# Attention row sums: the last adds of the diagonal tiles moved from GpSimd to VectorE

## The chip, the cores and the metric

One core of one Trainium2 chip runs the whole kernel. The metric is device time in microseconds (us) of one execution, and lower is better. Engines are named as in the profile: PE is TensorE, PEld its weight loads, DVE is VectorE, ACT is ScalarE, POOL is GpSimd, SP is SyncE. All times in rows are microseconds from the start of the profiled span, and "ns" is written where it is meant.

## What is computed

The program is one model layer with four residual parts; only the first, a segment attention, is touched. Its core, for 2 batches x 16 heads, 2048 tokens, head size 16 and segments of 64 tokens, is:

```python
scores = jnp.einsum('bnhd,bmhd->bhnm', q, k) / jnp.sqrt(jnp.float32(Dh))
scores = jnp.where(causal, scores, neg)
att_t = jax.nn.softmax(scores_t, axis=-1)            # own and previous segment only
out_t = jnp.einsum('bhnm,bmhd->bhnd', att_t, v).reshape(b, H, r, seg, Dh)
att = jax.nn.softmax(scores, axis=-1)                # the whole causal row
awc = att.reshape(b, H, r, seg, L) * jnp.exp(index_decays)[None, :, None, :, None]
pcs = awc.sum(axis=-2)                               # column sums by segment
...
kv = jnp.einsum('bhrs,bshd,bshe->brhde', w, k, v)    # w: a decayed scan of pcs, normalised
```

So each row of scores needs a softmax over all its causal columns, and for that the sum of the row's exponentials. A row tile of 128 tokens has its exponentials in pieces: the diagonal tile (128 columns) and up to two chunks of up to 1024 columns to the left of it. Each piece is taken against its own row minimum of negated scores, and the pieces are joined afterwards.

## The kernel before

`phase_attend` (from line 348) runs the attention stage. It walks over 32 heads (batch x head). The 16 row tiles of a head are grouped in four quads of four tiles, `QUADS = [(i, 7 - i, 8 + i, NT - 1 - i) for i in range(NQ)]`, so 128 quads g in all; quad r of a head is g % 4.

A quad's work is a list of units. Unit 0 is the window of the four tiles (the 64 columns before the diagonal tile and the diagonal tile itself, 192 columns each); units 1, 2, ... are the chunks to the left (four of them in quad 0 of a head, six in the others). A unit goes through three engines in turn: PE writes the scores to one of three PSUM buffers S (`window` line 757, `scores` line 776), DVE takes the row minima (`window_minima` line 673, `minima` line 681), ACT takes the exponentials (`window_exps` line 597, `exps` line 609). For chunks ACT accumulates the row sums as it goes, into rs[..., 1] and rs[..., 2]. For the diagonal tiles, whose exponentials lie in the tile Tt, the row sum rs[..., 0] is made by POOL in `diag_sums` (line 539): 64 columns are added to the other 64, then 32 to 32, and so on down to one, for the four tiles of the quad at once. That is seven additions, each behind a semaphore of the one before.

What follows in a quad: DVE takes the minimum over the pieces (`tops`, line 688); POOL takes differences to it (`differences`, line 512); ACT makes factors of them (`factors`, line 618); POOL multiplies them with rs and adds them up (`weights`, line 518, which waits for the factors by s_f and for rs by s_ds); DVE takes the reciprocal of that total (`inverses`, line 693); POOL scales and spreads the weights into c2, which the PE column sums (`sums`, line 830) of that quad use. Beside that, PE transposes the window tiles into the PSUM tile M, DVE copies M to TTs (`keep_transposed`, line 697), PE multiplies TTs with the values (`values`, line 809), DVE scales that to the output (`outputs`, line 703).

The order on each engine is written out by hand, and every engine works its queue in order:

- DVE (from line 727), for each g: window_minima(g+1); minima(g+1, 1); minima(g+1, 2); keep_transposed(g); minima(g+1, 3); inverses(g); outputs(g); the other minima of g+1; tops(g+1).
- POOL (from line 568), for each g: weights(g); then, in three of the four quads of a head, products of keys and values for a head's K^T V (5, 5 or 6 tiles of 128x256, `products`, line 553); then differences(g+1) and diag_sums(g+1). The products come between weights and differences after quad 3, quad 0 and quad 1 (from the second head on for the last two), and not after quad 2.
- ACT (from line 640): window_exps(g+1), exps(g+1, 1), factors(g), exps(g+1, 2), ...
- PE (from line 890), for each g: window(g+1), sums(g-1, tile 0), scores(g+1, 1), first half of transposes(g), sums(g-1, tile 1), scores(g+1, 2), second half of transposes(g), a part of sums, scores(g+1, 3), a part of sums, values(g), scores(g+1, 4), sums, scores(g+1, 5), sums, then a piece of the head's K^T V work, scores(g+1, 6).

Below, "step r" is the stretch in which DVE takes the minima of quad r of a head, and finishes the quad before it. POOL's row sums for that quad before are made in the same step: in steps 1, 2 and 3 behind 5, 5 and 6 products, in step 0 with no products before them.

Of the kernel before, what the change touches and what calls it, by code (L numbers as in the profile page):

```python
# [8 lines left out]
ALU = mybir.AluOpType  # L9
ACT = mybir.ActivationFunctionType  # L10
AX = mybir.AxisListType
ds = bass.ds

P = 128
# [6 lines left out]
H, DH, SEG = 16, 16, 64  # L21
# [320 lines left out]
NQ = 4  # L342
# [5 lines left out]
def phase_attend(nc, q_parts, k_parts, k_tok, v_tok, terrace_mix, index_decays, mega_decays, Y, kv_dram, x, q_full, wc, kvc,  # L348
                 q0, x0, wc_s):

    with ExitStack() as ctx:
        m = Mem(nc, ctx, "at_")
        TW = SEG + P
# [14 lines left out]
        def unit(g, k):  # L368
            return g // NQ * UH + first[g % NQ] + k
# [20 lines left out]
        Tt = m.sb("Tt", [P, NQ, NQ, TW])  # L390
        TTs = m.sb("TTs", [P, 2, NQ * P])
        mn, rs = m.sb("mn", [P, NQ, NQ, KK]), m.sb("rs", [P, NQ, NQ, KK])
        top, diff = m.sb("top", [P, 2, NQ]), m.sb("diff", [P, 2, NQ, KK])
        f, fr = m.sb("f", [P, NQ, NQ, KK]), m.sb("fr", [P, NQ, KK])
        half = m.sb("half", [P, NQ, P // 2])
        tot, inv = m.sb("tot", [P, 2, NQ]), m.sb("inv", [P, 2, NQ])
        tot2, fi = m.sb("tot2", [P, NQ]), m.sb("fi", [P, NQ, KK])
        c2 = m.sb("c2", [P, 2, NQ, KK, 2 * PAD + 2])
# [15 lines left out]
        s_half = m.sem("half_sums")  # L414
        s_ds, s_w, s_c2 = m.sem("diag_sums"), m.sem("weights"), m.sem("c2")
# [65 lines left out]
        def _(pool):  # L481
# [30 lines left out]
            def differences(g):  # L512
                pool.wait_ge(s_top, g + 1)
                pool.tensor_tensor(diff[:, g % 2, :, :], mn[:, g % NQ, :, :],
                                   top[:, g % 2, :].unsqueeze(2).to_broadcast([P, NQ, KK]), ALU.subtract
                                   ).then_inc(s_diff, 1)
# [19 lines left out]
                                   eid[:, h, :].unsqueeze(1).unsqueeze(1).to_broadcast([P, NQ, KK, 2]),  # L536
                                   ALU.mult).then_inc(s_c2, 1)

            def diag_sums(g):
                pool.wait_ge(s_E, unit(g, 0) + 1)  # L540
                w = P // 2
                pool.tensor_tensor(half[:, :, 0:w], Tt[:, g % NQ, :, SEG:SEG + w], Tt[:, g % NQ, :, SEG + w:TW], ALU.add
                                   ).then_inc(s_half, 1)
                step = 6 * g + 1
                while w > 2:
                    w //= 2
                    pool.wait_ge(s_half, step)
                    pool.tensor_tensor(half[:, :, 0:w], half[:, :, 0:w], half[:, :, w:2 * w], ALU.add).then_inc(s_half, 1)  # L548
                    step += 1
                pool.wait_ge(s_half, step)  # L550
                pool.tensor_tensor(rs[:, g % NQ, :, 0], half[:, :, 0], half[:, :, 1], ALU.add).then_inc(s_ds, 1)

            def products(n, t0, t1):
                u = n % 2
                if t0 == 0:
                    pool.wait_ge(kv_in[u], (n // 2 + 1) * KV_LOADS)
                    if n:
                        pool.wait_ge(s_KV, n)
                k3 = kh[:, u, :].rearrange("p (t d) -> p t d", t=NT)
                v3 = vh[:, u, :].rearrange("p (t e) -> p t e", t=NT)  # L560
                for t in range(t0, t1):
                    ins = pool.tensor_tensor(kvo[:, t, 0:DH * DH].rearrange("p (d e) -> p d e", d=DH),  # L562
                                             k3[:, t, :].unsqueeze(2).to_broadcast([P, DH, DH]),
                                             v3[:, t, 0:DH].unsqueeze(1).to_broadcast([P, DH, DH]), ALU.mult)
                if t1 == NT:
                    ins.then_inc(s_kvo, 1)

            differences(0)
            diag_sums(0)
            for g in range(NG):  # L570
                n, q = divmod(g, NQ)
                weights(g)
                if q == 3:
                    products(n, 0, 5)
                elif n and q == 0:
                    products(n - 1, 5, 10)
                elif n and q == 1:
                    products(n - 1, 10, NT)
                if g + 1 < NG:
                    differences(g + 1)  # L580
                    diag_sums(g + 1)
            products(NHEAD - 1, 5, NT)

        @block.scalar
# [78 lines left out]
        @block.vector  # L663
        def _(dve):
            dve.wait_ge(cin, 80)
            dve.wait_ge(made, 7)
            nc.vector.tensor_scalar(lam[:, :], lam_raw[:, :], float(SEG), float(np.log(2.0)), ALU.mult,
                                    ALU.min).then_inc(s_lam, 1)
            nc.vector.tensor_scalar(gap[:, :], gap_i[:, :], 0.0, None, ALU.max).then_inc(s_lam, 1)
            dve.wait_ge(cdone, 1)  # L670
            dve.wait_ge(s_ready, 2)

            def window_minima(g):
                v = unit(g, 0)
                dve.wait_ge(s_S, v + 1)
                nc.vector.tensor_reduce(  # L676
                    mn[:, g % NQ, :, 0].rearrange("p (b s) -> p b s", b=2),
                    S[v % NS_B][:, :].rearrange("p (b c) -> p b c", b=2)[:, :, 0:2 * TW].rearrange(
                        "p b (s c) -> p b s c", s=2), AX.X, ALU.min).then_inc(s_mn, 1)

            def minima(g, k):
                q = g % NQ
                v = unit(g, k)
                s, j, c0, w = units[q][k - 1]
                dve.wait_ge(s_S, v + 1)
                nc.vector.tensor_reduce(mn[:, q, s, 1 + j:2 + j], S[v % NS_B][:, 0:w], AX.X, ALU.min).then_inc(s_mn, 1)  # L686

            def tops(g):
                q = g % NQ
                dve.wait_ge(s_mn, unit_end(g))  # L690
                nc.vector.tensor_reduce(top[:, g % 2, :], mn[:, q, :, :], AX.X, ALU.min).then_inc(s_top, 1)

            def inverses(g):
                dve.wait_ge(s_tot, g + 1)
                nc.vector.reciprocal(inv[:, g % 2, :], tot[:, g % 2, :]).then_inc(s_inv, 1)

            def keep_transposed(g):
                dve.wait_ge(s_TT, 2 * g + 2)
                if g >= 2:
                    dve.wait_ge(s_O, g - 1)  # L700
                nc.vector.tensor_copy(TTs[:, g % 2, :], M[:, :]).then_inc(s_TTs, 1)

            def outputs(g):
                n, q = divmod(g, NQ)
                b, h = divmod(n, H)
                o = M[:, 0:NQ * EV].rearrange("p (s e) -> p s e", s=NQ)
                dve.wait_ge(s_O, g + 1)
                nc.vector.reciprocal(inv_t[:, g % 2, :], o[:, :, DH]).then_inc(s_invt, 1)
                dve.wait_ge(s_invt, g + 1)
                for c in range(2):  # L710
                    ins = nc.vector.scalar_tensor_tensor(
                        Y[:, b * NT + c * 8 + q:b * NT + c * 8 + 8 - q:7 - 2 * q, h * DH:(h + 1) * DH], o[:, 2 * c:2 * c + 2, 0:DH], tw[:, 0:1],
                        inv_t[:, g % 2, 2 * c:2 * c + 2].unsqueeze(2).to_broadcast([P, 2, DH]), ALU.mult, ALU.mult)
                ins.then_inc(s_Y, 1)

            def normalise(n):
                u = n % 2
                dve.wait_ge(s_K2, n + 1)
                nc.vector.tensor_scalar(den[:, :], M[0:R, DH * DH:KVW], NOISE_EPS, None, ALU.add).then_inc(s_den, 1)
                dve.wait_ge(s_den, 2 * n + 1)  # L720
                nc.vector.reciprocal(rden[:, :], den[:, :]).then_inc(s_den, 1)
                dve.wait_ge(s_den, 2 * n + 2)
                if n >= 2:
                    dve.wait_ge(kv_out[u], n // 2 * 16)
                nc.vector.tensor_scalar(kvn[:, u, :], M[0:R, 0:DH * DH], rden[:, 0:1], None, ALU.mult).then_inc(s_kvn, 1)

            window_minima(0)
            for k in range(1, 1 + len(units[0])):
                minima(0, k)
            tops(0)  # L730
            for g in range(NG):
                n, q = divmod(g, NQ)
                if g + 1 == NG:
                    inverses(g)
                    keep_transposed(g)
                    outputs(g)
                    if n:
                        normalise(n - 1)
                    break
                window_minima(g + 1)  # L740
                for k in range(1, 1 + len(units[(g + 1) % NQ])):
                    minima(g + 1, k)
                    if k == 2:
                        keep_transposed(g)
                    if k == 3:
                        inverses(g)
                        outputs(g)
                tops(g + 1)
                if n and q == 3:
                    normalise(n - 1)  # L750
            normalise(NHEAD - 1)
# [2240 lines left out]
```

## Time and profile before

| | us |
|---|---|
| time, median of 3 executions | 2660.86 |
| lowest and highest of them | 2658.14 and 2662.69 |
| the profiled execution's own time | 2661.16 |
| its span in the trace | 2659.5 |

The span is what the trace covers; the 1.7 us between it and that execution's own time lie outside of it. The attention stage with its 128 quads takes about the stretch from 130 to 1220 us of the span. It repeats from head to head to within a few hundredths of a microsecond, so one head is read closely and stands for all. In the timeline view a row is: start, duration, engine, line, operation, tile written <- tile read, shapes, how many instructions were merged (xN), and in brackets the idle time of that engine just before it with what ended it. Engines start an instruction shortly before the one ahead of it ends, so starts and durations overlap a little.

### The profile page before, as it was taken

Reading aid. Unit: us, or ns where it says so; the run is one execution under the profiler, and the core shown is the slowest. Engines: PE = TensorE matmul, PEld = TensorE weight load, DVE = VectorE, ACT = ScalarE, POOL = GpSimd, SP = SyncE. Lnnn points to the kernel's source line nnn. Section 1 sums busy time; section 2 is a strip of 40 time slices with the busy share of each in tenths; the row PEclk is TensorE's granted clock in tenths of the full one; section 3 lists DMA queues with packets and bytes.
Section 4 is the critical chain, followed back from the end, with each engine's and each line's share of the span. In section 5 each row is a group of like instructions: output and inputs, shape, how many; then the busy total and the mean of one; then the engine's idle time right before and its main releaser. Section 6 shows DMA issues by size and latency. Waiting matters only on the chain. (4 is left out here: it accounts for less than half of the span.)

```text
span 2659.5 us, 73687 instructions
## 1 busy us (share of the span) xinstructions
PE 2296.5 (86%) x27120; PEld 1529.5 (58%) x27120; DVE 1846.3 (69%) x4635; ACT 1560.5 (59%) x3827; POOL 1535.2 (58%) x3170
## 2 busy tenths in 40 slices
PE   8689999999999999997968935499999999787891
PEld 5435555555555555555647834377777777665781
DVE  6568888888888888884654555377777776476465
ACT  5467777777777777773443322366666665465230
POOL 3347777777777777777674546445554444247461
PEclk9879999999999999998999965699999999689896
DMA  6811111111112111113356654201111111553555
GB/s 218 246 47 39 39 39 39 39 39 39 39 52 54 39 39 39 37 29 121 128 135 198 215 183 146 96 29 43 51 50 49 48 42 32 184 183 121 146 155 199
DMA packets 187409, 243.50 MB, mean 92 GB/s; under 512 B 41400, under 2 KB 144709, under 8 KB 185136
## 3 DMA queue, kind: packets, MB, share of 16 engines
q1 hardware_dynamic: 160656, 182.07, 22.8%
q0 software_dynamic: 19872, 50.41, 5.6%
q10 hardware_dynamic: 6528, 6.31, 0.8%
q8 instruction: 222, 3.64, 0.6%
q14 instruction: 131, 1.07, 0.1%
HBM read 136.09 MB, written 106.50 MB: 91 GB/s over the span
## 5 line engine op out<-in xcount | busy, mean ns | idle before, releaser
L686 DVE TENSOR_REDUCE at_mn<-at_S 128x1 f32<-128x1024 f32 (+4 forms) x704 | 611.8, 879 | 156.8 <-PE at_S L785 152.2
L615 ACT ACTIVATE at_E<-at_S,at_mn 128x1024 f32<-128x1024 f32 (+4 forms) x704 | 596.3, 848 | 202.3 <-DVE at_mn L686 200.6
L825 PE MATMUL at_pcs<-at_E,at_c 128*32 128x256 f32 (+1 forms) x4864 | 435.0, 347 | 0.0
L785 PE MATMUL at_S<-at_sk,at_sq 96*128 96x512 bf16 (+3 forms) x1152 | 334.3, 355 | 28.6 <-ACT at_E L615 23.4
L562 POOL TENSOR_TENSOR at_kvo<-at_kh,at_vh 128x256 f32<-128x256 f32 x512 | 303.7, 627 | 0.0
L825 PEld LDWEIGHTS at_pcs<-at_E,at_c 128*32 128x32 f32 x4864 | 186.8, 109 | 87.2 <-issue 81.5
L1301 POOL DMA_INDIRECT expert_out<-m_ysb,m_dst x158 | 155.4, 984 | 133.6 <-DVE m_dst L1483 120.2
L548 POOL TENSOR_TENSOR at_half<-at_half 128x128 f32<-128x128 f32 (+4 forms) x640 | 185.6, 290 | 50.1
L825 PE MATMUL at_pcs<-at_Tt,at_c 128*32 128x128 f32 x1024 | 209.6, 287 | 0.0
L605 ACT ACTIVATE at_Tt<-at_S,at_mn 128x192 f32<-128x192 f32 x512 | 173.4, 426 | 43.2 <-DVE at_mn L676 43.2
L785 PEld LDWEIGHTS at_S<-at_sk,at_sq 96*128 96x128 bf16 x1152 | 78.6, 97 | 203.4 <-issue 116.6
L1613 PE MATMUL m_b<-m_wgu,m_xT 128*128 x632 | 167.3, 388 | 1.6 <-issue 0.9
L2547 PEld LDWEIGHTS gl_S<-gl_X,gl_Y 32*64 32x64 f32 (+1 forms) x8448 | 111.9, 128 | 63.5 <-issue 34.0
L2547 PE MATMUL gl_S<-gl_X,gl_Y 32*64 32x32 f32 (+2 forms) x8448 | 137.5, 225 | 12.2 <-ACT gl_A L2271 12.0
L615 ACT ACTIVATION_READ_ACCUMULATOR at_E<-at_S,at_mn 128x1 f32 x704 | 144.4, 205 | 0.0
L1354 ACT ACTIVATE m_sg<-m_b 128x128 f32<-128x128 f32 x158 | 43.8, 277 | 169.1 <-PE m_b L1613 169.1
L1613 PEld LDWEIGHTS m_b<-m_wgu,m_xT 128*128 128x128 f32 x632 | 120.0, 194 | 24.0 <-issue 8.0
L676 DVE TENSOR_REDUCE at_mn<-at_S 128x4 f32<-128x768 f32 x128 | 121.1, 946 | 13.3 <-PE at_S L771 13.1
L2179 POOL DMA_INDIRECT expert_out<-gl_ysb,gl_dst x64 | 64.4, 1007 | 106.7 <-ACT gl_ysb L2295 94.5
L805 PEld LDWEIGHTS at_M<-at_ident,at_Tt 64*128 64x128 f32 x1024 | 83.2, 139 | 71.6 <-issue 64.8
L805 PE MATMUL at_M<-at_ident,at_Tt 64*128 64x64 f32 x1024 | 117.5, 235 | 7.1 <-ACT at_pcsT L632 7.1
L1488 DVE TENSOR_TENSOR m_hd<-m_sg,m_b 128x128 f32<-128x128 f32 x158 | 45.4, 288 | 109.5 <-ACT m_sg L1354 109.5
(394 smaller groups left out, 5585.8 us busy)
## 6 DMA issues: line engine op xcount, KB each, us to landing
m_xg<-expert_rows SPq DMA_DIRECT2D x158, 129.0 KB
at_sq<-q_parts SPq DMA_DIRECT2D x192, 64.0 KB, 2.3
at_sk<-k_parts SPq DMA_DIRECT2D x192, 64.0 KB, 2.2
memory_rows<-m_blank SPq DMA_DIRECT2D x8, 1032.0 KB, 4.4
gl_hx<-memory_rows SPq DMA_DIRECT2D x32, 258.0 KB, 3.5
m_wgu<-in_f_wgu SPq DMA_DIRECT2D x2, 4096.0 KB, 14.5
m_yin<-expert_out SPq DMA_DIRECT2D x8, 1024.0 KB, 7.0
rt_yin<-expert_out SPq DMA_DIRECT2D x7, 1024.0 KB, 9.2
```

Source lines behind the costliest of these rows:

```text
L548: pool.tensor_tensor(half[:, :, 0:w], half[:, :, 0:w], half[:, :, w:2 * w], ALU.add).then_inc(s_half, 1)
L562: ins = pool.tensor_tensor(kvo[:, t, 0:DH * DH].rearrange("p (d e) -> p d e", d=DH), k3[:, t, :].unsqueeze(2).to_broadcast([P, DH, DH]), v ...
L605: ins = nc.scalar.activation(Tt[:, q, s, :], S[v % NS_B][:, at:at + TW], ACT.Exp, bias=mn[:, q, s, 0:1], scale=-1.0)
L615: nc.scalar.activation(E[:, at:at + w], S[v % NS_B][:, 0:w], ACT.Exp, bias=mn[:, q, s, 1 + j:2 + j], scale=-1.0, accum_out=rs[:, q, s, 1 + ...
L676: nc.vector.tensor_reduce(mn[:, g % NQ, :, 0].rearrange("p (b s) -> p b s", b=2), S[v % NS_B][:, :].rearrange("p (b c) -> p b c", b=2)[:, ...
L686: nc.vector.tensor_reduce(mn[:, q, s, 1 + j:2 + j], S[v % NS_B][:, 0:w], AX.X, ALU.min).then_inc(s_mn, 1)
L785: ins = nc.tensor.matmul(S[v % NS_B][:, c:c + cw], sq[:, u, t * P:(t + 1) * P], sk[:, u, c0 + c:c0 + c + cw], start=True, stop=True)
L805: ins = nc.tensor.transpose(M[:, s * P + e * SEG:s * P + (e + 1) * SEG], Tt[half, q, s, e * SEG:e * SEG + P], ident[half, half])
L825: ins = nc.tensor.matmul(pcs[j * R:(j + 1) * R, cols[0]:cols[1]].rearrange("p (b c) -> p b c", c=P), lhsT, rhs, start=(n, j) not in touche ...
L1301: pool.indirect_dma_start(out=yb.rearrange("t (j d) -> (t j) d", j=TOPK), out_offset=bass.IndirectOffsetOnAxis(ap=dst[:, t, :], axis=0), i ...
L1613: ins = nc.tensor.matmul(bank[4 + t % 2][:, 0:2 * MH], xT[:, t % 2, k, :], wgu[:, k, ds(at, D)], start=(k == 0), stop=(k == KC - 1))
L2547: return nc.tensor.matmul(out, Y[r_h, i % 2, l, u * P + keys:u * P + keys + out.shape[0]], queries, start=True, stop=True)
```

## The change

POOL's function adds only 64 + 64, 32 + 32 and 16 + 16 columns and leaves four tiles of 16 columns; DVE sums these 16 columns in one reduction, queued right behind the first chunk's minima of the following quad (minima(g+1, 1)), and in the last quad ahead of inverses. The small tile half gets a second buffer, and POOL waits for DVE's sum of two quads before it writes one again. POOL's `weights` waits for s_ds as before, which DVE now raises.

```diff
--- before.py
+++ after.py
@@ -392,7 +392,7 @@
         mn, rs = m.sb("mn", [P, NQ, NQ, KK]), m.sb("rs", [P, NQ, NQ, KK])
         top, diff = m.sb("top", [P, 2, NQ]), m.sb("diff", [P, 2, NQ, KK])
         f, fr = m.sb("f", [P, NQ, NQ, KK]), m.sb("fr", [P, NQ, KK])
-        half = m.sb("half", [P, NQ, P // 2])
+        half = m.sb("half", [P, 2, NQ, P // 2])
         tot, inv = m.sb("tot", [P, 2, NQ]), m.sb("inv", [P, 2, NQ])
         tot2, fi = m.sb("tot2", [P, NQ]), m.sb("fi", [P, NQ, KK])
         c2 = m.sb("c2", [P, 2, NQ, KK, 2 * PAD + 2])
@@ -536,19 +536,17 @@
                                    eid[:, h, :].unsqueeze(1).unsqueeze(1).to_broadcast([P, NQ, KK, 2]),
                                    ALU.mult).then_inc(s_c2, 1)
 
-            def diag_sums(g):
+            def diag_halves(g):
                 pool.wait_ge(s_E, unit(g, 0) + 1)
-                w = P // 2
-                pool.tensor_tensor(half[:, :, 0:w], Tt[:, g % NQ, :, SEG:SEG + w], Tt[:, g % NQ, :, SEG + w:TW], ALU.add
+                if g >= 2:
+                    pool.wait_ge(s_ds, g - 1)
+                z = half[:, g % 2, :, :]
+                pool.tensor_tensor(z[:, :, 0:64], Tt[:, g % NQ, :, SEG:SEG + 64], Tt[:, g % NQ, :, SEG + 64:TW], ALU.add
                                    ).then_inc(s_half, 1)
-                step = 6 * g + 1
-                while w > 2:
-                    w //= 2
-                    pool.wait_ge(s_half, step)
-                    pool.tensor_tensor(half[:, :, 0:w], half[:, :, 0:w], half[:, :, w:2 * w], ALU.add).then_inc(s_half, 1)
-                    step += 1
-                pool.wait_ge(s_half, step)
-                pool.tensor_tensor(rs[:, g % NQ, :, 0], half[:, :, 0], half[:, :, 1], ALU.add).then_inc(s_ds, 1)
+                pool.wait_ge(s_half, 3 * g + 1)
+                pool.tensor_tensor(z[:, :, 0:32], z[:, :, 0:32], z[:, :, 32:64], ALU.add).then_inc(s_half, 1)
+                pool.wait_ge(s_half, 3 * g + 2)
+                pool.tensor_tensor(z[:, :, 0:16], z[:, :, 0:16], z[:, :, 16:32], ALU.add).then_inc(s_half, 1)
 
             def products(n, t0, t1):
                 u = n % 2
@@ -566,7 +564,7 @@
                     ins.then_inc(s_kvo, 1)
 
             differences(0)
-            diag_sums(0)
+            diag_halves(0)
             for g in range(NG):
                 n, q = divmod(g, NQ)
                 weights(g)
@@ -578,7 +576,7 @@
                     products(n - 1, 10, NT)
                 if g + 1 < NG:
                     differences(g + 1)
-                    diag_sums(g + 1)
+                    diag_halves(g + 1)
             products(NHEAD - 1, 5, NT)
 
         @block.scalar
@@ -685,6 +683,10 @@
                 dve.wait_ge(s_S, v + 1)
                 nc.vector.tensor_reduce(mn[:, q, s, 1 + j:2 + j], S[v % NS_B][:, 0:w], AX.X, ALU.min).then_inc(s_mn, 1)
 
+            def diag_sums(g):
+                dve.wait_ge(s_half, 3 * g + 3)
+                nc.vector.tensor_reduce(rs[:, g % NQ, :, 0], half[:, g % 2, :, 0:16], AX.X, ALU.add).then_inc(s_ds, 1)
+
             def tops(g):
                 q = g % NQ
                 dve.wait_ge(s_mn, unit_end(g))
@@ -731,6 +733,7 @@
             for g in range(NG):
                 n, q = divmod(g, NQ)
                 if g + 1 == NG:
+                    diag_sums(g)
                     inverses(g)
                     keep_transposed(g)
                     outputs(g)
@@ -740,6 +743,8 @@
                 window_minima(g + 1)
                 for k in range(1, 1 + len(units[(g + 1) % NQ])):
                     minima(g + 1, k)
+                    if k == 1:
+                        diag_sums(g)
                     if k == 2:
                         keep_transposed(g)
                     if k == 3:
```

## Rows read from the trace of the kernel before

**Rows 1.** Stretches: us, busy PE, PEld, DVE, ACT, POOL, then PE clock, DMA.
```profile
600.00:800.00 200.00, 193.55 (x2267) 100.63 (x2265) 167.23 (x318) 156.11 (x401) 141.27 (x407) 1.00 0.18 46
...
160.00:170.00 10.00, 10.00 (x70) 4.03 (x62) 5.07 (x10) 4.33 (x12) 1.92 (x9) 0.50 0.00 0
```

**Rows 2.** Timeline of PE in steps 1, 2 and 3 of one head.
```profile
625.38 0.23 PE L817 MATMUL at_M<-at_vs,at_TTs 128*64 128x17 f32 x1
...
626.89 0.61 PE L785 MATMUL at_S<-at_sk,at_sq 96*128 96x512 bf16 x2
...
630.05 0.28 PE L785 MATMUL at_S<-at_sk,at_sq 96*128 96x256 bf16 x1 [0.71 <-ACT at_E L615]
...
633.30 0.23 PE L817 MATMUL at_M<-at_vs,at_TTs 128*64 128x17 f32 x1
...
641.86 0.23 PE L817 MATMUL at_M<-at_vs,at_TTs 128*64 128x17 f32 x1
```

**Rows 3.** Timeline of POOL in steps 1, 2, 3 and the step 0 behind them.
```profile
622.77 0.21 POOL L514 TENSOR_TENSOR at_diff<-at_mn,at_top 128x12 f32<-128x12 f32 x1
...
623.74 1.77 POOL L548 TENSOR_TENSOR at_half<-at_half 128x128 f32<-128x128 f32 x5
...
626.50 0.20 POOL L526 TENSOR_TENSOR at_tot<-at_tot,at_fr 128x4 f32<-128x4 f32 x1
...
627.46 2.98 POOL L562 TENSOR_TENSOR at_kvo<-at_kh,at_vh 128x256 f32<-128x256 f32 x5
630.40 0.21 POOL L514 TENSOR_TENSOR at_diff<-at_mn,at_top 128x12 f32<-128x12 f32 x1
...
638.77 0.21 POOL L514 TENSOR_TENSOR at_diff<-at_mn,at_top 128x12 f32<-128x12 f32 x1
...
647.70 0.21 POOL L514 TENSOR_TENSOR at_diff<-at_mn,at_top 128x12 f32<-128x12 f32 x1 [4.17 <-DVE at_top L691]
```

**Rows 4.** Groups by line and shape: busy us, mean ns, idle us before.
```profile
L548 POOL TENSOR_TENSOR at_half<-at_half 128x128 f32<-128x128 f32 x128 | 58.5, 457 | 10.0
L548 POOL TENSOR_TENSOR at_half<-at_half 128x64 f32<-128x64 f32 x128 | 40.8, 319 | 10.0
...
L551 POOL TENSOR_TENSOR at_rs<-at_half 128x4 f32<-128x4 f32 x128 | 26.0, 203 | 10.0
...
L691 DVE TENSOR_REDUCE at_top<-at_mn 128x4 f32<-128x12 f32 x128 | 21.2, 166 | 4.4
```

**Rows 5.** Timeline of DVE in the same four steps.
```profile
622.55 0.27 DVE L686 TENSOR_REDUCE at_mn<-at_S 128x1 f32<-128x128 f32 x1
623.45 0.96 DVE L686 TENSOR_REDUCE at_mn<-at_S 128x1 f32<-128x768 f32 x1 [0.62 <-PE at_S L785]
624.32 0.68 DVE L701 COPY at_TTs<-at_M 128x512 f32<-128x512 f32 x1
625.14 1.22 DVE L686 TENSOR_REDUCE at_mn<-at_S 128x1 f32<-128x1024 f32 x1
626.74 0.18 DVE L695 RECIPROCAL at_inv<-at_tot 128x4 f32<-128x4 f32 x1 [0.37 <-POOL at_tot L526]
...
631.71 0.82 DVE L686 TENSOR_REDUCE at_mn<-at_S 128x1 f32<-128x640 f32 x1 [0.69 <-PE at_S L785]
632.45 0.68 DVE L701 COPY at_TTs<-at_M 128x512 f32<-128x512 f32 x1
...
633.40 1.22 DVE L686 TENSOR_REDUCE at_mn<-at_S 128x1 f32<-128x1024 f32 x1 [0.27 <-PE at_S L785]
...
639.94 0.69 DVE L686 TENSOR_REDUCE at_mn<-at_S 128x1 f32<-128x512 f32 x1 [0.66 <-PE at_S L785]
...
646.73 0.69 DVE L686 TENSOR_REDUCE at_mn<-at_S 128x1 f32<-128x512 f32 x1 [1.39 <-PE at_S L785]
...
648.40 1.08 DVE L686 TENSOR_REDUCE at_mn<-at_S 128x1 f32<-128x896 f32 x1
649.68 1.23 DVE L686 TENSOR_REDUCE at_mn<-at_S 128x1 f32<-128x1024 f32 x1 [0.20 <-PE at_S L785]
```

## The prediction, made before the change was run

> **What bounds the kernel now.** I read the busy time by stretches first, then the timelines of PE, POOL and DVE over one head. In the attention stage PE is busy 193.55 of 200 us at a granted clock of 1.00, DVE 167.23, ACT 156.11, POOL 141.27 [rows 1]. So PE sets the pace, and all its pauses together are 6.45 us in 200. The longest is 0.71 us at the end of step 1: scores wait for an S buffer that ACT must empty [rows 2]. PE's queue is in order, and no other engine has room to do PE's work for it: whatever stops PE for longer than now is added to the time, and the most that can be won is those 3%. POOL is the least busy, but it is not idle where it counts. In step 1 DVE's reciprocal waits 0.37 us for POOL's total [rows 5], so the sums are already late there. In step 0 POOL instead idles 4.17 us ahead of its differences [rows 3].
>
> **What the change removes.** Per quad POOL loses four additions of 4x8 to 4x1 outputs, none shorter than 0.203 us, each behind a gap of 10.0/128 = 0.08 us [rows 4]: at least 1.1 us. It would shorten POOL's way to the total. Except for the 0.37 us in step 1, DVE's reciprocal does not wait for that total now, so the removal is worth nothing elsewhere: the reciprocal stands behind the third chunk's minima in DVE's queue.
>
> **What it adds.** DVE gets one reduction of 64 columns to 4 per quad. The trace has no such operation. The nearest rows are a reduction of 12 to 4 at 0.166 us [rows 4] and one of 128 to 1 at 0.27 us [rows 5]. A straight line between them gives 0.21 us, which I take. DVE starts an instruction about 0.09 us before the last one ends (0.96 us from 623.45, next start 624.32) [rows 5], so it displaces what follows by 0.12 us, with 0.08 and 0.18 us as the ends.
>
> The larger addition is a wait. DVE now stops behind the first chunk's minima until POOL's third addition is done. Queued behind it on DVE are the second chunk's minima, the copy of the transposed window tiles, and the third minima; ACT waits for the minima, and PE for the copy, before its products with the values. Third addition: the second one starts 0.97 us after the differences (622.77 to 623.74) [rows 3], takes 0.457 us, then 0.08 us of gap, then 0.319 us [rows 4]. That is 1.82 us after the differences start. I take the handoff from POOL to DVE as 0.04 us (total ends 626.70, reciprocal starts 626.74) [rows 3, 5]; the ends are 0 and the 0.17 us that PE takes after DVE's copy (632.45 + 0.68 to 633.30) [rows 2, 5].
>
> **Step 1** (products ahead of POOL's part). Additions end at 622.77 + 1.82 = 624.59. DVE is through with the first minima at 622.82, idles to 624.63, and starts the second minima at 624.75 where they started at 623.45 [rows 5]: 1.30 us late. Of the old time 0.62 us was a wait for PE, which is why the delay is not longer. The copy follows, ends at 625.00 + 1.30 = 626.30, and 0.17 us later, at 626.47, PE can start its values, which started at 625.38 [rows 2]. **PE is held 1.09 us.** Does it come back by the end of the step? Scores of the fifth chunk started at 626.89 and took 0.61 us [rows 2]; they are 1.09 us late, and so are their minima, ACT's exponentials and the buffer for which PE already paused at 630.05. It does not. POOL is less late: with the copy at 625.62 (0.68 us), the third minima (1.22 us) and two overlaps of 0.09 us, the reciprocal comes at 627.34 instead of 626.74 [rows 5]. POOL's weights and products are 0.60 us late.
>
> **Step 2.** Differences at 630.40 + 0.60 = 631.00 [rows 3], additions done 632.82, DVE resumes 632.86, second minima 632.98 instead of 631.71 [rows 5]: 1.27 us late. Here PE was already waiting for the copy (633.13 to 633.30) [rows 2, 5], so all of it reaches PE. PE is 1.27 us late, 0.18 more than before the step. The third minima wait for scores that are 1.09 us late, and POOL leaves this step 1.09 us late.
>
> **Step 3** (6 products). Differences at 638.77 + 1.09 = 639.86 [rows 3], additions done 641.68, second minima 641.84 instead of 639.94 [rows 5]: 1.90 us late. The copy starts 0.60 us after (0.69 less the overlap), lasts 0.68 us, and PE follows 0.17 us later, at 643.29 where its values started at 641.86 [rows 2]: PE is now 1.43 us late.
>
> **Step 0** (no products ahead). Additions done at 647.70 + 1.82 = 649.52 [rows 3]; the first minima end at 649.48 and the second waited for PE until 649.68 [rows 5]. The reduction fits into that wait to within 0.01 us. PE has no pause in this step to give anything back.
>
> **Sum.** 1.43 + 0.01 = 1.44 us per head. The pattern needs products ahead of POOL's part: 31 of each of the three steps, as the first head has none in two of its steps. 31 x 1.44 = 45 us. The first head and the last quad differ by single additions, under 1 us, and are left out. The profiled execution's own time is 2661.16 us, 0.3 us above the median of the three, so the forecast is **2706 us**, 1.7% slower.
>
> **Bounds.** Half the reduction's uncertainty, or the handoff's, enters in each of the three steps in a row, up to threefold per head: -0.04 to +0.06 us for the reduction and -0.04 to +0.13 us for the handoff make -0.24 to +0.57 us per head, -7 to +18 us. If steps 2 and 3 add nothing, step 1 alone remains; with the reduction and the handoff at their low ends that is 31 x (1.09 - 0.08) = 31 us, 2692 us. So the forecast's own range is 2692 to 2724 us.
>
> **Rivals.**
> *PE catches up.* If PE's busy time hid slack, PE would take up its lateness in step 0, where DVE waits 1.39 us for PE's scores [rows 5]. Then 1.44 - 1.39 = 0.05 us per head remain, 31 x 0.05 = 2 us: 2663 us, no change that can be told. For it: weight loads are busy only 100.63 of 200 us [rows 1]. Against it: PE's matmuls show no pause in step 0, and that DVE waits for PE there at all says that PE is the late one. The Trainium skill, in "Trainium Kernel Development and Optimization", section "Performance Expectations", says that matmul busy time is a bad measure of how near a kernel is to its limit, since matmuls are pipelined, and that the busy share of weight loads is a good one. By that rule PE is half free, which is this rival; the waits ended by PE in step 0 speak against it here. 5%.
>
> *Faster: the wait is hidden.* The sums reach DVE before the second chunk's scores do. The reduction then lies inside the 0.62 to 0.69 us that DVE waits for PE anyway [rows 5], POOL's total comes over 0.37 us earlier, and the pause of 0.71 us behind it shrinks: 31 x 0.37 = 11 us, 2650 us. It decides at 623.45 in step 1: POOL's third addition would have to end there, and by its rows ends at 624.59, with the differences alone starting at 622.77 [rows 3]. 4%.
>
> *The clock falls.* PE's longer pauses could lower the granted clock. At the start of the stage it was 0.50, the 1.2 GHz level, and PE ran 70 matmuls in 10 us, while at 1.00 it ran 2267 in 200, or 113 in 10 [rows 1]. Each tenth of some 1090 us of attention at the lower level would cost 109 x (1 - 70/113) = 41 us: 2747 us or more. Against it: pauses of 0.71 us once a head leave the clock at 1.00 now [rows 1, 2]. The Trainium skill, "TensorE: Matmul & The Clock Gate", section "HAM oscillation — how this bites in real kernels", tells of kernels whose clock drops again in each wait between their matmuls; no row here shows that for pauses like the ones I expect. 4%.
>
> **How the numbers follow.** The forecast's case has 87%, the three rivals 5, 4 and 4%. About 0.2%, 5 us, is what a measurement here can tell from no change. Slower by more takes the forecast and the clock, 91%; within it the case of PE catching up, 5%; faster 4%. The range is the forecast's own, 2692 to 2724 us, as its case leaves out only 13%.
>
> **What would show it.** In the changed trace DVE idles before the new reduction in steps 1, 2 and 3, released by POOL's additions, some 1.8 us in step 1 and little or nothing in step 0. PE pauses ahead of its values for about 1.1 us in step 1 and a few tenths in steps 2 and 3, released by the copy TTs. The reciprocal no longer waits for POOL. A head takes 1.4 us longer, and PE's busy share in the stage falls from 97 to about 93%. I am wrong if the waits before the reduction are short, if the wait is there and PE's values start no later, or if step 0 takes the delay back.

## The result, and the profile after

The changed kernel takes 2700.93 us (median of 7, 2695.97 to 2702.34) against 2661.34 us before (median of 8): ratio 1.0146, 95% interval 1.0135 to 1.0158. It is slower by some 40 us; forecast were 2706 us, in a range of 2692 to 2724.

First the stretches (columns as in rows 1). PE's busy time in the attention stage fell from 193.55 to 186.50 us in 200, the clock stayed at 1.00, and POOL has far less to do:

```profile
600.00:800.00 200.00, 186.50 (x2165) 96.94 (x2160) 162.85 (x331) 152.41 (x389) 118.68 (x306) 1.00 0.15 39
```

Next PE's timeline at the first product with the values of each step: step 3, step 0, steps 1, 2 and 3 of the next head. These answer to rows 2:

```profile
626.08 0.23 PE L822 MATMUL at_M<-at_vs,at_TTs 128*64 128x17 f32 x1
...
635.83 0.23 PE L822 MATMUL at_M<-at_vs,at_TTs 128*64 128x17 f32 x1
...
644.10 0.20 PE L822 MATMUL at_M<-at_vs,at_TTs 128*64 128x17 f32 x1 [1.01 <-DVE at_TTs L703]
...
652.11 0.23 PE L822 MATMUL at_M<-at_vs,at_TTs 128*64 128x17 f32 x1
...
660.83 0.23 PE L822 MATMUL at_M<-at_vs,at_TTs 128*64 128x17 f32 x1
```

The kernel before had, beside rows 2, its values of the two steps 0 around them here:

```profile
618.20 0.23 PE L817 MATMUL at_M<-at_vs,at_TTs 128*64 128x17 f32 x1
...
651.61 0.23 PE L817 MATMUL at_M<-at_vs,at_TTs 128*64 128x17 f32 x1
```

From one such row to the next is the length of a step, and the differences show where the time went:

| from values to values, us | before | after | longer by | forecast |
|---|---|---|---|---|
| step 0 to step 1 | 7.18 | 8.27 | 1.09 | 1.09 |
| step 1 to step 2 | 7.92 | 8.01 | 0.09 | 0.18 |
| step 2 to step 3 | 8.56 | 8.72 | 0.16 | 0.16 |
| step 3 to step 0 | 9.75 | 9.75 | 0.00 | 0.01 |
| a head | 33.41 | 34.75 | 1.34 | 1.44 |

31 x 1.34 = 42 us, and the two profiled spans are 42.6 us apart (2702.1 and 2659.5).

What holds PE is read on the other two engines. POOL in step 1 (rows 3 show the same before), up to the differences of step 2:

```profile
640.42 0.21 POOL L514 TENSOR_TENSOR at_diff<-at_mn,at_top 128x12 f32<-128x12 f32 x1
...
641.92 0.32 POOL L549 TENSOR_TENSOR at_half<-at_half 128x64 f32<-128x64 f32 x1
...
648.65 0.21 POOL L514 TENSOR_TENSOR at_diff<-at_mn,at_top 128x12 f32<-128x12 f32 x1
```

DVE from step 3 over step 0 and step 1 to step 2 (rows 5 before):

```profile
624.61 0.22 DVE L688 TENSOR_REDUCE at_rs<-at_half 128x4 f32<-128x64 f32 x1 [1.26 <-POOL at_half L549]
...
633.78 0.22 DVE L688 TENSOR_REDUCE at_rs<-at_half 128x4 f32<-128x64 f32 x1
...
640.19 0.27 DVE L684 TENSOR_REDUCE at_mn<-at_S 128x1 f32<-128x128 f32 x1
642.27 0.22 DVE L688 TENSOR_REDUCE at_rs<-at_half 128x4 f32<-128x64 f32 x1 [1.82 <-POOL at_half L549]
642.41 0.95 DVE L684 TENSOR_REDUCE at_mn<-at_S 128x1 f32<-128x768 f32 x1
643.27 0.68 DVE L703 COPY at_TTs<-at_M 128x512 f32<-128x512 f32 x1
...
645.00 0.17 DVE L697 RECIPROCAL at_inv<-at_tot 128x4 f32<-128x4 f32 x1
...
650.51 0.22 DVE L688 TENSOR_REDUCE at_rs<-at_half 128x4 f32<-128x64 f32 x1 [0.77 <-POOL at_half L549]
```

In step 1 DVE finishes the first minima at 640.46 and stands for 1.82 us. POOL's third addition ends at 642.24, the reduction starts 0.03 us later, and behind it come the second minima and the copy, which ends at 643.95; PE, idle for 1.01 us by then, starts its values at 644.10. The brackets give the wait of steps 3 and 2 as 1.26 and 0.77 us; in step 0 there is none. The reciprocal has lost the bracket that it had in rows 5. POOL's own new wait, for the second buffer of half, comes to 0.1 us in the whole run. By groups, over all quads, the waits before the reduction are 124.9 us, and those before the reciprocal are gone:

```profile
L688 DVE TENSOR_REDUCE at_rs<-at_half 128x4 f32<-128x64 f32 x128 | 28.3, 221 | 124.9 <-POOL at_half L549 122.8
...
L697 DVE RECIPROCAL at_inv<-at_tot 128x4 f32<-128x4 f32 x128 | 21.4, 167 | 0.9 <-POOL at_tot L526 0.9
```

### The profile page after: what moved, and what is told of

The parts are those of the page before. It is cut to its first block and busy times, and to the rows that moved or that the text cites. A ratio compares the mean times of both kernels' runs of the same rounds, so it can differ in the third digit from the quotient of the medians.

```text
span 2702.1 us, 73429 instructions
## 1 busy us (share of the span) xinstructions
PE 2307.0 (85%) x27120; PEld 1535.1 (57%) x27120; DVE 1862.3 (69%) x4763; ACT 1570.1 (58%) x3827; POOL 1423.5 (53%) x2658
## 5 line engine op out<-in xcount | busy, mean ns | idle before, releaser
L2153 POOL TENSOR_TENSOR gl_bd<-gl_state,gl_hmask 128x256 f32<-128x256 f32 x96 | 70.8, 760 | 86.0 <-DVE gl_state L2446 85.5
```

Of the source, the lines that this page charges most:

```text
L2153: ins = pool.tensor_tensor(out=bd[:, p, v, :, :], in0=st.unsqueeze(1).to_broadcast([P, GH, GV]), in1=hmask[:, :, :].to_broadcast([P, GH, G ...
```

## The experiments

Each was timed beside the kernel before on the same chip. The times in one table, then the readings:

| | us | kernel before, us | ratio, 95% interval |
|---|---|---|---|
| sums behind the copy | 2660.10 | 2659.11 | 1.0001 (0.9992 to 1.0010) |
| additions ahead of the products | 2657.57 | 2659.11 | 0.9992 (0.9983 to 1.0001) |
| wait alone | 2695.09 | 2659.11 | 1.0129 (1.0113 to 1.0144) |
| reduction alone | 2658.43 | 2659.11 | 0.9998 (0.9989 to 1.0007) |
| POOL stops at 32 columns | 2682.30 | 2658.40 | 1.0089 (1.0076 to 1.0103) |
| POOL stops at 8 columns | 2745.28 | 2658.40 | 1.0327 (1.0313 to 1.0342) |
| early sums in step 1 alone | 2694.15 | 2658.40 | 1.0135 (1.0119 to 1.0150) |
| early sums in steps 2 and 3 alone | 2666.26 | 2658.40 | 1.0030 (1.0019 to 1.0041) |
| 8 columns, step 1 not early | 2684.59 | 2658.99 | 1.0100 (1.0084 to 1.0115) |
| wait alone, steps 2 and 3 | 2673.06 | 2658.99 | 1.0053 (1.0039 to 1.0067) |
| all on POOL, ahead of the products | 2664.91 | 2658.99 | 1.0019 (1.0010 to 1.0028) |

**The wait or the work.** DVE got both a wait and 128 reductions of 0.22 us, 28 us in all, not far from the 40 us lost. Four kernels tell them apart. The first only moves the reduction down DVE's queue:

```diff
-                    if k == 1:
-                        diag_sums(g)
                     if k == 2:
                         keep_transposed(g)
+                        diag_sums(g)
```

> The changed kernel with the reduction two places later in DVE's queue, behind the copy of the transposed tiles. Same work on both engines. Theory W (the cost is DVE standing in its queue until POOL's third addition is done): in step 1 that addition ends 1.82 us after the differences, at 624.59 in the times of the kernel before, and the copy ends at 625.00, so nothing waits any more; the third minima wait for PE's scores anyway in steps 1 to 3. 2661 us, between 2656 and 2668; the reduction shows no wait. Rival D (the cost is the reduction's own time on DVE, the second busiest engine): 128 x 0.21 = 27 us stay, 2688 us or more.

It came to 2660.10 us, no different from before. The group of the reduction shows the wait gone, 2.1 us left of 124.9:

```profile
L688 DVE TENSOR_REDUCE at_rs<-at_half 128x4 f32<-128x64 f32 x128 | 26.9, 210 | 2.1 <-POOL at_half L549 2.1
```

The second leaves the reduction where the change put it and has POOL add earlier:

```diff
                 weights(g)
+                if g + 1 < NG:
+                    diag_halves(g + 1)
                 if q == 3:
                     products(n, 0, 5)
...
                     differences(g + 1)
-                    diag_halves(g + 1)
```

> The changed kernel with the reduction left in its place, but POOL's three additions issued right behind weights, ahead of the products and the differences. Theory W: POOL is done some 3 us earlier in steps 1 to 3, DVE finds the sums ready, and the 0.12 us of reduction lie inside its 0.62 to 0.74 us of waiting for PE's scores: 2661 us, between 2656 and 2668. POOL's differences come 1.6 us later; ACT's factors need them about then in step 1, where ACT may lose some 0.4 us that it idles away later. Rival D: 2688 us or more, as the reduction still runs in the same place.

2657.57 us, again no change, though the reduction stands in the same place. It has no wait at all, and the reciprocal's wait for POOL's total is 1.5 us in all:

```profile
L689 DVE TENSOR_REDUCE at_rs<-at_half 128x4 f32<-128x64 f32 x128 | 26.6, 208 | 0.0
...
L698 DVE RECIPROCAL at_inv<-at_tot 128x4 f32<-128x4 f32 x128 | 21.5, 168 | 1.5 <-POOL at_tot L526 1.5
```

The third and the fourth start from the kernel before and add one half of the cost each:

```diff
                     minima(g + 1, k)
+                    if k == 1:
+                        dve.wait_ge(s_half, 6 * g + 3)
                     if k == 2:
                         keep_transposed(g)
```

> The kernel before, all additions on POOL, with one thing added: DVE waits behind the first minima until POOL's third addition is done, and does nothing there. Theory W: step 1 holds PE 0.97 us, step 2 brings it to 1.03, step 3 to 1.19 us per head; 31 x 1.19 = 37 us, and as the changed kernel came out a little under its working (1.34 of 1.44 us per head), 33 to 37 us: 2694 to 2698 us. Rival D: no work is added to DVE, so 2661 us.

```diff
                     minima(g + 1, k)
+                    if k == 1:
+                        nc.vector.tensor_reduce(idle_sum[:, g % 2, :], idle[:, :, :], AX.X, ALU.add)
                     if k == 2:
                         keep_transposed(g)
```

> The kernel before, all additions on POOL, with one thing added: in the same place DVE sums 4 x 16 columns of a tile of zeros, with no wait for POOL; the result goes nowhere. Theory W: the 0.12 us lie inside DVE's wait for PE's scores in steps 1 to 3 and nearly so in step 0: 2661 us, at most 2664. Rival D: 27 us more, 2688 us.

The wait alone costs 36 us (2695.09 - 2659.11), the reduction alone nothing that can be told (2658.43). Two rows of the waits of the kernel with the bare wait (total us, times, longest; from 200 to 1200 us of the span) show the same chain as the change, with DVE's minima held by POOL and then PE by the copy:

```profile
DVE at_mn L686 <- POOL at_half L548: 113.4, 86, 1.8
...
PE at_M L819 <- DVE at_TTs L701: 27.1, 29, 0.9
```

So the wait is settled as the cause from both sides: removed in two ways, and put back by itself. The work is harmless where DVE finds the sums ready. Behind the wait it is not quite: a head takes 34.56 us with the bare wait and 34.75 us in the changed kernel, 1.14 and 1.34 us more than before, where the working has 1.19 and 1.44. DVE is late there, and the reduction displaces what follows; the prediction has a term of 0.12 us in each step for that. The intervals of the two ratios overlap, so only the traces show it.

**How the cost follows the length of the wait.** Where POOL stops sets when it is done.

```diff
-                pool.wait_ge(s_half, 3 * g + 2)
-                pool.tensor_tensor(z[:, :, 0:16], z[:, :, 0:16], z[:, :, 16:32], ALU.add).then_inc(s_half, 1)
...
-                nc.vector.tensor_reduce(rs[:, g % NQ, :, 0], half[:, g % 2, :, 0:16], AX.X, ALU.add).then_inc(s_ds, 1)
+                nc.vector.tensor_reduce(rs[:, g % NQ, :, 0], half[:, g % 2, :, 0:32], AX.X, ALU.add).then_inc(s_ds, 1)
```

> The changed kernel with one addition less on POOL (it stops at 32 columns) and a reduction of 32 columns per tile on DVE. Theory W: POOL is done 0.40 us earlier, the reduction displaces 0.18 instead of 0.12 us. Worked through as before: PE held 0.76 us in step 1, nothing more in step 2, 0.77 us by the end of step 3, nothing in step 0: 31 x 0.77 = 24 us, 2683 us. Rival H (what costs is that DVE waits for POOL in this place at all, whatever the length): 40 us as in the changed kernel, 2699 us.

2682.30 us, 24 us over before: as worked out, to the microsecond. PE's wait for the copy in step 1 is 19.8 us in 29 times, 0.68 us each:

```profile
PE at_M L820 <- DVE at_TTs L701: 19.8, 29, 0.8
```

The other way:

```diff
                 pool.tensor_tensor(z[:, :, 0:16], z[:, :, 0:16], z[:, :, 16:32], ALU.add).then_inc(s_half, 1)
+                pool.wait_ge(s_half, 4 * g + 3)
+                pool.tensor_tensor(z[:, :, 0:8], z[:, :, 0:8], z[:, :, 8:16], ALU.add).then_inc(s_half, 1)
...
-                nc.vector.tensor_reduce(rs[:, g % NQ, :, 0], half[:, g % 2, :, 0:16], AX.X, ALU.add).then_inc(s_ds, 1)
+                nc.vector.tensor_reduce(rs[:, g % NQ, :, 0], half[:, g % 2, :, 0:8], AX.X, ALU.add).then_inc(s_ds, 1)
```

> The changed kernel with one addition more on POOL (it stops at 8 columns) and a reduction of 8 columns per tile on DVE. Theory W: POOL is done 0.33 us later, the reduction displaces 0.10 us. PE held 1.4 us in step 1, 1.74 us by the end of step 3, and now step 0 waits too, 0.3 us: 31 x 2.0 = 63 us by the working, some 59 us in the proportion in which the changed kernel came out under its own: 2718 to 2722 us. Rival H: 2699 us.

2745.28 us, 87 us over before instead of some 60. A fixed price for waiting in this place (rival H) is refuted by both, but this one missed the working too. PE's timeline over two heads, each row the first product with the values of a step (step 0, 1, 2, 3, 0, ...), with one pair of score matmuls from step 1 of the second head:

```profile
581.88 0.23 PE L824 MATMUL at_M<-at_vs,at_TTs 128*64 128x17 f32 x1 [0.18 <-DVE at_TTs L705]
...
590.51 0.20 PE L824 MATMUL at_M<-at_vs,at_TTs 128*64 128x17 f32 x1 [1.38 <-DVE at_TTs L705]
...
598.82 0.23 PE L824 MATMUL at_M<-at_vs,at_TTs 128*64 128x17 f32 x1 [0.33 <-DVE at_TTs L705]
...
607.68 0.23 PE L824 MATMUL at_M<-at_vs,at_TTs 128*64 128x17 f32 x1 [0.22 <-DVE at_TTs L705]
...
617.67 0.23 PE L824 MATMUL at_M<-at_vs,at_TTs 128*64 128x17 f32 x1 [0.17 <-DVE at_TTs L705]
...
626.29 0.20 PE L824 MATMUL at_M<-at_vs,at_TTs 128*64 128x17 f32 x1 [1.37 <-DVE at_TTs L705]
...
628.09 1.04 PE L792 MATMUL at_S<-at_sk,at_sq 96*128 96x512 bf16 x2
...
635.49 0.23 PE L824 MATMUL at_M<-at_vs,at_TTs 128*64 128x17 f32 x1 [0.50 <-DVE at_TTs L705]
```

In the first head the steps are 8.63, 8.31, 8.86 and 9.99 us long: 1.45, 0.39, 0.30 and 0.24 more than before, 2.38 in all, where the working had 2.0. In the second head the step from 626.29 to 635.49 is 9.20 us, 1.28 more than before, and its pair of score matmuls takes 1.04 us where it took 0.61 [rows 2]. The stretches around it tell why (clock in the third column from the right; PE's pause is in the first line). The last two lines are the changed kernel in the same step of a head, the pause and then behind it:

```profile
625.00:626.00 1.00, 0.00 (x0) 0.00 (x0) 1.00 (x2) 0.42 (x1) 0.62 (x3) 1.00 0.30 78
...
628.00:629.00 1.00, 1.00 (x3) 0.13 (x2) 0.07 (x1) 0.86 (x4) 1.00 (x2) 0.50 0.42 131
629.00:630.00 1.00, 1.00 (x10) 0.33 (x10) 0.84 (x1) 0.22 (x1) 1.00 (x3) 0.50 0.26 66
...
631.00:632.00 1.00, 1.00 (x8) 0.44 (x6) 0.96 (x3) 1.00 (x3) 0.26 (x2) 1.00 0.00 0
```

```profile
643.00:644.00 1.00, 0.09 (x3) 0.00 (x0) 1.00 (x3) 0.61 (x1) 0.33 (x2) 1.00 0.10 29
...
646.00:647.00 1.00, 1.00 (x12) 0.47 (x12) 0.75 (x1) 1.00 (x5) 1.00 (x3) 1.00 0.52 135
```

Behind PE's pause of 1.37 us the granted clock is at 0.50, its 1.2 GHz level, for some 3 us. That does not happen in every head: in the first of the two it stayed at 1.00 behind a pause of 1.38 us, here in the stretch that answers to it:

```profile
592.00:593.00 1.00, 1.00 (x12) 0.37 (x12) 0.63 (x3) 1.00 (x4) 1.00 (x3) 1.00 0.41 131
```

POOL's differences in step 0 give the length of every head; the first and the last of 30 such rows:

```profile
214.37 0.21 POOL L514 TENSOR_TENSOR at_diff<-at_mn,at_top 128x12 f32<-128x12 f32 x1 [4.08 <-DVE at_top L695]
...
1265.26 0.21 POOL L514 TENSOR_TENSOR at_diff<-at_mn,at_top 128x12 f32<-128x12 f32 x1 [4.09 <-DVE at_top L695]
```

A head takes 1050.89 / 29 = 36.24 us on average. 11 of the 29 take 35.8 us, like the first head above; the other 18 take 36.3 to 36.9, and these are the heads in which the clock fell. So of the 87 us the clock's part is 31 x (36.24 - 35.79) = 14 us, and the longer wait's is 31 x 2.38 = 74 us, 11 more than worked out.

I had first read only the second of these heads, and took its 1.28 us for the step's price. To see whether the lower clock goes with the pause or with the longer additions, the pause of step 1 alone was taken away from the kernel with 8 columns:

```diff
-                    if k == 1:
+                    if k == 1 and q != 0:
                         diag_sums(g)
                     if k == 2:
                         keep_transposed(g)
+                        if q == 0:
+                            diag_sums(g)
```

> The kernel that stops at 8 columns, with the reduction of step 1 alone moved behind the copy; steps 2, 3 and 0 keep it behind the first minima. In the run with 8 columns everywhere, step 2 was 1.28 us longer than before, and the granted clock was at 0.50 for about 3 us behind PE's pause of 1.37 us in step 1. Theory C (that surcharge is the lower clock behind that pause): no such pause, the clock stays at 1.00, step 2 costs about 0.4 us, steps 3 and 0 about 0.4 together: 31 x 0.8 = 25 us over before, 2684 us. Rival (the surcharge is the longer additions in step 2 themselves): 31 x 1.8 = 56 us, 2714 us.

2684.59 us, 26 us over before, and the clock is at 1.00 through the stage (below, the stretch from 600 to 800 us). So, as theory C has it, the longer additions of steps 2, 3 and 0 alone do not bring the lower clock. The 61 us that went are the hold of step 1 and the clock's part: 31 x (1.45 + 0.45) = 59 us.

```profile
600.00:800.00 200.00, 189.10 (x2196) 98.45 (x2195) 163.36 (x329) 154.06 (x394) 122.53 (x326) 1.00 0.15 39
```

The Trainium skill, "TensorE: Matmul & The Clock Gate", section "HAM oscillation — how this bites in real kernels", describes a kernel that falls to the lower clock again in each of its waits. The kernel with 8 columns does so behind its longest pause of a head in 18 of 29 heads; the changed kernel's clock stays at 1.00 from 200 to 1200 us.

**Which steps pay.** The place of the sums was chosen by step.

```diff
-                    if k == 1:
+                    if k == 1 and q == 0:
                         diag_sums(g)
                     if k == 2:
                         keep_transposed(g)
+                        if not (q == 0):
+                            diag_sums(g)
```

> The reduction stands behind the first minima in step 1 alone; in the other three steps it stands behind the copy, where no wait was seen. Theory W, with a chain from step to step: step 1 holds PE 1.09 us and nothing gives it back: 31 x 1.09 = 34 us, 2693 us. If PE can catch up in steps 2 and 3, less than 20 us are left.

2694.15 us, 36 us over before; forecast were 34. PE's wait in step 1 is 1.10 us each (32.0 us in 29 times) and nothing behind it gives that back (the row below). A head is 1.22 us longer than before; the 0.13 us beyond 1.09 come from step 0, where the reduction now stands behind the copy with no wait to hide in: the reciprocal there, and POOL's differences of step 1, come 0.13 us later than in the changed kernel.

```profile
PE at_M L824 <- DVE at_TTs L703: 32.0, 29, 1.1
```

The complement has `q in (1, 2)` in place of `q == 0`:

> The reduction stands behind the first minima in steps 2 and 3, and behind the copy in steps 1 and 0. In the changed kernel these two steps were 0.09 and 0.16 us longer than before, 0.25 us per head. Theory W: that was little only because PE came to them late already. By itself step 2 holds PE 0.67 us, POOL leaves it 0.34 us late, and step 3 ends 0.68 us late: 31 x 0.68 = 21 us, 2680 us. Rival (the steps' shares simply add up): 31 x 0.25 = 8 us, 2667 us.

2666.26 us, 8 us over before. My working (21 us) missed and the plain sum of the shares hit. Why was open: it was worked out from the times of the kernel before, in which POOL's total is late in step 1 and the reciprocal waits for it. With the four additions gone, the reciprocal, and with it POOL's next products and differences, come earlier. To test this, the bare wait was put into the kernel before for these two steps:

```diff
                     minima(g + 1, k)
+                    if k == 1 and q in (1, 2):
+                        dve.wait_ge(s_half, 6 * g + 3)
                     if k == 2:
                         keep_transposed(g)
```

> The kernel before, all additions on POOL, with DVE's bare wait for the third addition in steps 2 and 3 alone. It differs from the run with the reduction in these two steps in that POOL's total is as late as before, so that DVE's reciprocal in step 1 waits its 0.37 us for it. Theory L (the two steps cost only 8 us there, instead of 21, because the four additions taken from POOL let it leave step 1 some 0.46 us earlier): without that lead step 2 holds PE about 0.45 us: 31 x 0.45 to 0.55 = 14 to 17 us, 2672 to 2675 us. Rival (the lead does not matter, the handoffs were just estimated too long): 8 us or less, 2666 us.

2673.06 us, 14 us over before, though DVE does less there than in the kernel of 8 us. The reciprocal's wait in step 1 is back, 0.37 us each:

```profile
DVE at_inv L695 <- POOL at_tot L526: 10.8, 29, 0.4
```

The lead itself can be read from PE's values in step 1 to POOL's differences in step 2: 4.54 us with early sums in steps 2 and 3 (the first two rows), 5.01 us with the bare wait there (the last two):

```profile
628.83 0.23 PE L824 MATMUL at_M<-at_vs,at_TTs 128*64 128x17 f32 x1
...
633.37 0.21 POOL L514 TENSOR_TENSOR at_diff<-at_mn,at_top 128x12 f32<-128x12 f32 x1
```

```profile
631.73 0.23 PE L819 MATMUL at_M<-at_vs,at_TTs 128*64 128x17 f32 x1
...
636.74 0.21 POOL L514 TENSOR_TENSOR at_diff<-at_mn,at_top 128x12 f32<-128x12 f32 x1
```

So taking additions off POOL does have a worth, as a lead into the next step, where that step waits for POOL. The last run asks whether it has any without such a wait:

```diff
                 weights(g)
+                if g + 1 < NG:
+                    diag_sums(g + 1)
                 if q == 3:
                     products(n, 0, 5)
...
                     differences(g + 1)
-                    diag_sums(g + 1)
```

> The kernel before, all additions on POOL and nothing on DVE, with the sums issued ahead of the products and the differences. DVE's reciprocal in step 1 should no longer wait for POOL's total. If that wait of 0.37 us cost time, 31 x 0.37 = 11 us are won, 2647 us. Theory: behind it the fifth minima wait for PE's scores, so nothing is won, 2658 us, within 3 us of the run in which VectorE has the last adds and POOL issues first; then moving adds to VectorE is worth nothing in any order.

2664.91 us, 6 us over before, and 7 us over the run with the last additions on DVE and the same order: my "within 3 us" is refuted. It does not test the gain of 11 us, as the reciprocal still waits for POOL here (18.8 us in all); that was tested above, where it hardly waited and nothing was won. The groups show what I had left out: seven additions ahead of the products push the differences back, and ACT, in order too, stands before its factors for them:

```profile
L621 ACT ACTIVATE at_f<-at_diff 128x12 f32<-128x12 f32 x128 | 27.9, 218 | 93.6 <-POOL at_diff L514 93.6
```

In step 1 the factors come so late that POOL's total is late too, and DVE's reciprocal waits 0.54 us for it where it waited 0.37 us before. A head is longer by the same 0.17 us (33.59 us against 33.42 on average), 31 x 0.17 = 5 of the 6 us:

```profile
629.18 0.18 DVE L696 RECIPROCAL at_inv<-at_tot 128x4 f32<-128x4 f32 x1 [0.54 <-POOL at_tot L526]
```

With three additions ahead, ACT's wait for the differences is 6.7 us in all:

```profile
L619 ACT ACTIVATE at_f<-at_diff 128x12 f32<-128x12 f32 x128 | 30.0, 234 | 6.7 <-POOL at_diff L514 6.7
```

No version beat the kernel before beyond its interval; POOL's three additions ahead of the products came nearest, with 0.9983 to 1.0001.

## Why the prediction was right, and where it was not

- *Third addition 1.82 us behind the differences:* 640.42 to 642.24, 1.82 us. *Handoff to DVE 0.04 us:* 0.03. *Reduction 0.21 us, displacing 0.12:* 0.22, and 0.14 from start to start (642.27 to 642.41).
- *Step 1 holds PE 1.09 us and does not give it back:* 1.09 us. The kernel with early sums in step 1 alone loses 36 us, so there is no catching up.
- *Step 2 adds 0.18 us:* 0.09. This is the term that was mis-sized. The prediction says that PE was already waiting for the copy in step 2 (633.13 to 633.30) and takes those 0.17 us for the handoff. That row was misread: it has no idle time in brackets, and by the trace PE was in a pair of score matmuls until 633.36:

```profile
632.76 0.60 PE L785 MATMUL at_S<-at_sk,at_sq 96*128 96x512 bf16 x2
```

In the changed kernel PE starts 0.15 us after the copy in step 1 (643.95 to 644.10), but 0.05 us after it in step 2 (the copy at 651.38 + 0.68, PE at 652.11) and 0.06 us in step 3. The misread handoff accounts for most of the 0.10 us by which a head came out shorter than worked out, and 31 x 0.10 = 3 us of the 5 us between forecast and median. PE's pauses ahead of the values in steps 2 and 3, expected as "a few tenths", came to 0.03 and 0.08 us.
- *Steps 3 and 0 add 0.16 and 0.01 us:* 0.16 and 0.00. Step 3's hit is partly luck: its working has the same 0.17 us in it, which drops out of the difference between two steps. PE's lateness behind step 3 was worked out as 1.43 us and came to 1.34.
- *The removed additions are worth nothing outside the reciprocal's wait:* nothing was found outside it. But that wait in step 1 is where they have a worth, and the sum of the prediction had the earlier reciprocal in it. The lead they give POOL takes 6 us off the cost of steps 2 and 3 where those wait early (8 instead of 14 us), and where the additions stand ahead of the differences, three cost nothing and seven 6 us.
- *Rival, PE catches up:* refuted. What PE loses in step 1 is lost at the end: a head is 1.34 us longer, and 1.22 us with early sums in step 1 alone. The rule in the Trainium skill's "Trainium Kernel Development and Optimization", section "Performance Expectations", is that the busy share of weight loads tells better than that of matmuls how near a kernel is to its limit. By it PE had half its time free (96.94 us of 200), and the runs do not bear that out for this stage.
- *Rival, faster by 11 us:* its condition was not met, and its price was wrong as well. With POOL's three additions ahead of the products the condition is met, the reciprocal waits 1.5 us in the whole run instead of 0.37 us per head, and the time does not change beyond the interval. Its trace shows where the 0.37 us go: the fifth chunk's minima, with no wait before, now wait as long for PE's scores, which are no earlier:

```profile
626.33 2.09 DVE L685 TENSOR_REDUCE at_mn<-at_S 128x1 f32<-128x1024 f32 x2 [0.38 <-PE at_S L791]
```

- *Rival, the clock falls:* not here, PE's pause of 1.01 us left it at 1.00. One addition more on POOL, and it fell in 18 of 29 heads, for 14 us in all, less than the rival's 41 us.

## What to carry to other kernels

A handover from a less busy engine to a busier one costs by where the receiver must stand for it, not by the work that moves: find the sender's finishing time in the trace and queue the receiving instruction behind it. Compare that time with what the receiver's queue holds next, and follow the next instructions to the engine that sets the pace: 1.82 us of waiting on DVE became 1.09 us on PE, since DVE would have waited 0.62 us of it for PE's scores anyway and PE came to its values only 0.38 us behind the copy. When a helper's work is moved forward in its own queue, see also what it pushes back there.

## What the runs showed of the hardware that was not expected

- One more addition of 0.25 us on POOL brought the granted clock to 0.50 for some 3 us behind PE's pause of 1.37 us, in 18 of 29 heads, and not in the other 11; it was the smaller part (14 us) of a loss of 87 us. Behind pauses of 1.01 us (the changed kernel) and 1.10 us (early sums in step 1 alone) the clock read 1.00 from 200 to 1200 us. What decides between the 18 and the 11 stays open, and it is not the length of the pause alone: early in the stage a pause of 1.45 us left the clock at 1.00 (changed kernel, before PE's values at 192.39), and one of 1.35 us was followed by 0.50 for some 3 us (bare wait, before its values at 191.46).
- PE starts its values 0.15 us after DVE's copy when it had been idle for 1.01 us, and 0.05 to 0.06 us after it in the steps where it was held for a short time (0.03 and 0.08 us). The other runs agree: 0.15 us behind pauses of 0.68, 1.10 and 1.37 us, 0.05 us behind one of 0.36 us (bare wait in steps 2 and 3).
